# First attention of a four-layer kernel: output projection placed inside the next batch's heads, scores and exponentials in one ring of three buffers

### What is the reference?

```python
x = L0_attn_x                                   # (4, 512, 512) float32
x = x + _L0_attn_ref(_layernorm(x, axis=-1), Wq, Wk, Wv, Wo)      # the stage of the change
x = x + _L0_ffn_ref(_layernorm(x, axis=-1), w_fc, w_proj)
x = x + _L1_attn_ref(_layernorm(x, axis=-1), ...)
x = x + _L1_ffn_ref(_layernorm(x, axis=-1), ...)

def _L0_attn_ref(x, Wq, Wk, Wv, Wo):            # 16 heads of 32, 4 groups of keys and values
    q, k, v = x @ Wq.T, x @ Wk.T, x @ Wv.T      # split into heads
    att = einsum('bkgqd,bkjd->bkgqj', q, k) / sqrt(32)
    att = where(mask, att, -inf)                # causal, band of 256, and the first 4 keys
    att = softmax(att, axis=-1)
    y = einsum('bkgqj,bkjd->bkgqd', att, v)     # heads put side by side: (b, 512, 512)
    return y @ Wo.T
```

### Which lines change?

The output projection of a batch is issued in eight products a step in steps 0 to 5 of the next batch's heads, in banks 6 and 7, and added to x by VectorE in steps 2, 3, 5 and 6; only the last batch has it at its end. The first batch is taken out of the loop. x of the next batch is turned ahead of the last mix, its statistics and its normalisation are in steps 12 and 14, and the high and low parts of y have buffers of their own. Masked scores have three buffers and the exponentials overwrite them; the ring of transposed ones goes from six to five. GpSimd no longer widens the reciprocals of the row sums: TensorE reads each as 32 columns at stride zero. The two sums over the next layer's weights go from steps 6 and 12 to the projections. The mask is stored for the last two tiles alone, and the first two are read out of these.

```diff
 
+MASK_OFFSET = [256, 128, 0, 384]
+MASK_COLS = 896
+
 SCORE_PLACE = [(0, 0), (1, 0), (0, 128), (2, 0)]
 
 PT_PLACE = [(3, 0), (4, 0), (5, 0), (4, 384)]
 PT_OFFSET = [0, 512, 1024, 896]
 
 ROW_ORDER = (1, 0, 2, 3)
-PT_RING = 6
+PT_RING = 5
 R_RING = 8
+M_RING = 3
...
-        masked = sb("a_masked", [P, 2, SCORE_COLS])
-        probs = sb("a_probs", [P, 2, SCORE_COLS])
+        masked = sb("a_masked", [P, M_RING, SCORE_COLS])
+        probs = masked
         probs_t = sb("a_probs_t", [P, PT_RING, SCORE_COLS])
 
-        w_raw = masked
+        w_raw = masked[:, 0:2, :]
...
-        rowsum = sb("a_rowsum", [P, 2, TPB])
-        rinv = sb("a_rinv", [P, 2, TPB])
-        rinv_wide = sb("a_rinv_wide", [P, R_RING, TPB, HS])
+        low = sb("a_low", [P, M_RING, TPB])
+        rowsum = sb("a_rowsum", [P, M_RING, TPB])
+        rinv = sb("a_rinv", [P, R_RING, TPB])
...
-        y_hi, y_lo = xt_hi, xt_lo
+        y_hi = sb("a_y_hi", [P, GROUPS, SEQ], F32R)
+        y_lo = sb("a_y_lo", [P, GROUPS, SEQ], F32R)
...
+        OUT_STEPS, LATE_BANKS = 6, (6, 7, 6, 7)
+        ADD_AT = {2: 0, 3: 1, 5: 2, 6: 3}
+        STATS_AT, NORM_AT = 12, 14
+
         def batches(engine, batch):
 
-            with engine.Fori(0, BATCH - 1) as b:
+            batch(0, True)
+            with engine.Fori(1, BATCH - 1) as b:
                 batch(b, True)
             batch(BATCH - 1, False)
+
+        def has_previous(b):
+
+            return not (isinstance(b, int) and b == 0)
...
+                def load_piece(j):
+                    if j:
+                        sp.wait_ge(piece_summed, b * 2 + 1)
+                    else:
+                        sp.wait_ge(xn_turned, b * TPB + TPB)
+                    sp.dma_start(flat_xn, next_weights[bass.ds(b * 2 + j, 1)].rearrange("a p n -> p (a n)"))\
+                      .then_inc(piece_loaded, 16)
+
+                load_piece(0)
...
+                load_piece(1)
                 sp.wait_ge(qk_hi_ready, b * 5 + 5)
                 sp.wait_ge(qk_lo_ready, b * 5 + 5)
...
-                for h in range(HEADS):
-                    if h >= R_RING:
-
-                        pool.wait_ge(mixed, b * GROUPS + (h // PER_GROUP - 1))
-                    wait_apart(pool, rinv_ready, b * HEADS + (h + 1))
-                    pool.tensor_scalar(rinv_wide[:, h % R_RING, :, :],
-                                       rinv[:, h % 2, :].unsqueeze(2).broadcast_to([P, TPB, HS]), 1.0, None,
-                                       ALU.mult).then_inc(rinv_wide_ready, 1)
...
+                def sum_piece(n):
+                    act.wait_ge(piece_loaded, b * 32 + 16 * (n + 1))
+                    act.activation(flat_xn, flat_xn, ACT.Abs, accum_out=piece_sum[:, bass.ds(b * 2 + n, 1)])\
+                       .then_inc(piece_summed, 1)
 
                 for n, (slot, bank) in enumerate(zip((4, 0, 1, 2, 3), QK_BANKS)):
                     act.wait_ge(projected, b * PRODUCTS + (n + 1))
                     act.activation(qk_hi[:, slot, :], psum[:, bank, :], ACT.Copy).then_inc(qk_hi_ready, 1)
+                    if n == 1:
+                        sum_piece(0)
+                sum_piece(1)
...
+                    if g == 0 and has_previous(b):
+
+                        act.wait_ge(out_ready, b * TPB)
...
-                        if s >= 2:
-
-                            act.wait_ge(turned, b * HEADS + s - 1)
                         for n, i in enumerate(ROW_ORDER):
                             act.wait_ge(masked_ready, (b * HEADS + s) * TPB + n + 1)
                             o, w = SCORE_OFFSET[i], P * (i + 1)
-                            act.activation(probs[:, s % 2, o:o + w], masked[:, s % 2, o:o + w], ACT.Exp,
-                                           bias=low[:, s % 2, i:i + 1], scale=-1.0,
-                                           accum_out=rowsum[:, s % 2, i:i + 1]).then_inc(exp_ready, 1)
-                    if s in (6, 12):
-                        n = (6, 12).index(s)
-                        act.wait_ge(piece_loaded, b * 32 + 16 * (n + 1))
-                        act.activation(flat_xn, flat_xn, ACT.Abs, accum_out=piece_sum[:, bass.ds(b * 2 + n, 1)])\
-                           .then_inc(piece_summed, 1)
-                    if ends:
+                            act.activation(probs[:, s % M_RING, o:o + w], masked[:, s % M_RING, o:o + w], ACT.Exp,
+                                           bias=low[:, s % M_RING, i:i + 1], scale=-1.0,
+                                           accum_out=rowsum[:, s % M_RING, i:i + 1]).then_inc(exp_ready, 1)
+                    if ends and s < HEADS:
                         keep_y((s - 3) // PER_GROUP - 1)
-                if more:
-                    keep_x(b + 1)
-
-            keep_x(0, True)
+                    if more and s == HEADS + 1:
+                        keep_x(b + 1)
+                keep_y(GROUPS - 1)
...
                 def mask_scores(h):
 
-                    if h >= 2:
-                        dve.wait_ge(exp_ready, (b * HEADS + h - 1) * TPB)
+                    if h >= M_RING:
+                        dve.wait_ge(turned, b * HEADS + h - (M_RING - 1))
                     for n, i in enumerate(ROW_ORDER):
                         wait_apart(dve, scores_ready, (b * HEADS + h) * TPB + (1, 3, 3, 4)[n])
                         bank, c = SCORE_PLACE[i]
-                        o, w = SCORE_OFFSET[i], P * (i + 1)
-                        dve.tensor_tensor_reduce(masked[:, h % 2, o:o + w], psum[:, bank, c:c + w], mask[:, o:o + w],
+                        o, m, w = SCORE_OFFSET[i], MASK_OFFSET[i], P * (i + 1)
+                        dve.tensor_tensor_reduce(masked[:, h % M_RING, o:o + w], psum[:, bank, c:c + w], mask[:, m:m + w],
                                                  -(HS ** -0.5), -MASKED, ALU.add, ALU.min,
-                                                 low[:, h % 2, i:i + 1]).then_inc(masked_ready, 1)
+                                                 low[:, h % M_RING, i:i + 1]).then_inc(masked_ready, 1)
 
                 def invert(h):
                     dve.wait_ge(exp_ready, (b * HEADS + h + 1) * TPB)
-                    if h >= 2:
-
-                        dve.wait_ge(rinv_wide_ready, b * HEADS + h - 1)
-                    dve.reciprocal(rinv[:, h % 2, :], rowsum[:, h % 2, :]).then_inc(rinv_ready, 1)
+                    if h >= R_RING:
+                        dve.wait_ge(mixed, b * GROUPS + (h // PER_GROUP - 1))
+                    dve.reciprocal(rinv[:, h % R_RING, :], rowsum[:, h % M_RING, :]).then_inc(rinv_ready, 1)
...
+                def add_out(b, t, bank):
+                    dve.wait_ge(out_ready, b * TPB + (t + 1))
+                    tile = row(x_res, b * TPB + t)
+                    dve.tensor_tensor(tile, psum[:, bank, :], tile, ALU.add).then_inc(added, 1)
+
+                for s in range(HEADS + 3):
                     if s < HEADS:
                         mask_scores(s)
+                    if s in ADD_AT and has_previous(b):
+                        add_out(b - 1, ADD_AT[s], LATE_BANKS[ADD_AT[s]])
                     if 0 <= s - 1 < HEADS:
                         invert(s - 1)
                     if 0 <= s - 2 < HEADS:
@@ -400,19 +414,19 @@
                         keep_y_low((s - 4) // PER_GROUP - 1)
                     if s >= PER_GROUP + 3 and (s - 3) % PER_GROUP == 0:
                         normalise((s - 3) // PER_GROUP - 1)
-                    if more and s == HEADS:
+                    if more and s == STATS_AT:
                         statistics(b + 1)
-                    if more and s == HEADS + 1:
+                    if more and s == NORM_AT:
                         normalise_x(b + 1)
 
+                if more:
+                    for t in range(TPB):
+                        keep_x_low(b + 1, t)
+                normalise(GROUPS - 1)
                 keep_y_low(GROUPS - 1)
-
-                for t in range(TPB):
-                    dve.wait_ge(out_ready, b * TPB + (t + 1))
-                    tile = row(x_res, b * TPB + t)
-                    dve.tensor_tensor(tile, psum[:, 4 + t, :], tile, ALU.add).then_inc(added, 1)
-                    if more:
-                        keep_x_low(b + 1, t)
+                if not more:
+                    for t in range(TPB):
+                        add_out(b, t, 4 + t)
...
-            def turn_x(b):
-                for t in range(TPB):
+            def turn_x(b, tiles=range(TPB)):
+                for t in tiles:
...
+                if has_previous(b):
+
+                    pe.wait_ge(rinv_rows_ready, b * GROUPS)
...
                 def mix(g):
                     heads = range(PER_GROUP * g, PER_GROUP * (g + 1))
-                    pe.wait_ge(rinv_wide_ready, b * HEADS + heads[-1] + 1)
+                    pe.wait_ge(rinv_ready, b * HEADS + heads[-1] + 1)
                     if g:
                         pe.wait_ge(y_ready, b * GROUPS + g)
                     else:
```

(97 more changed lines are left out.)

### What does the profiler show before the change?

One profiled execution on the slowest core, in us unless ns is written; L12 is line 12 of the kernel. 1 busy time (PEld: TensorE's weight loads), 2 busy tenths in 40 slices (PEclk: granted clock), 3 DMA queues, 4 the chain that ended last, 5 costly groups with the idle time before them and its releaser, 6 DMA issues. The chain is left out here.

```text
span 2491.1 us, 39313 instructions
## 1 busy us (share of the span) xinstructions
PE 2191.6 (88%) x12122; PEld 1821.0 (73%) x12123; DVE 1416.3 (57%) x3144; ACT 1038.7 (42%) x2327; POOL 403.6 (16%) x488
## 2 busy tenths in 40 slices
PE   5787787489998769999999999999699799999997
PEld 4565665367776657888888888888478578788785
DVE  4645636577775556778787777787542432422421
ACT  3755738144443444444444444444421322422421
POOL 0100101243441220000000000000116022322321
PEclk9999989789999889999999999999899899999998
DMA  6130312300000101011000110000412343533432
GB/s 181 39 87 18 90 43 56 135 1 0 0 0 1 40 13 43 22 35 30 18 25 24 32 30 17 26 26 5 156 35 36 122 122 59 136 75 59 105 56 40
DMA packets 60555, 126.97 MB, mean 51 GB/s; under 512 B 16144, under 2 KB 18704, under 8 KB 56864
## 3 DMA queue, kind: packets, MB, share of 16 engines
q1 hardware_dynamic: 46816, 97.41, 13.4%
q0 software_dynamic: 13632, 28.37, 6.3%
HBM read 79.04 MB, written 22.65 MB: 41 GB/s over the span
## 5 line engine op out<-in xcount | busy, mean ns | idle before, releaser
L2483 PE MATMUL e_psum<-e_w_hi,e_xt_hi 128*128 (+1 forms) x464 | 187.8, 405 | 13.1 <-DVE e_w_lo L2372 7.2
L2483 PE MATMUL e_psum<-e_w_hi,e_xt_lo 128*128 (+1 forms) x464 | 182.9, 394 | 0.0
L2483 PE MATMUL e_psum<-e_w_lo,e_xt_hi 128*128 (+1 forms) x464 | 182.7, 394 | 0.0
L1509 ACT ACTIVATE d_probs<-d_probs,d_low 128x128 f32<-128x128 f32 (+3 forms) x256 | 142.3, 557 | 76.3 <-DVE d_low L1597 76.2
L1626 DVE SCALAR_TENSOR_TENSOR x_res<-d_psum,d_rinv,x_res 128x512 f32<-128x512 f32 x256 | 172.8, 739 | 1.1 <-PE d_psum L1644 1.1
L364 DVE CUSTOM_DVE_ANT_0 a_masked<-a_psum,a_mask 128x256 f32<-128x256 f32 (+3 forms) x256 | 114.9, 487 | 102.5 <-PE a_psum L476 95.2
L488 PE MATMUL a_psum<-ident,a_probs 128*128 128x128 f32 x640 | 94.9, 303 | 64.4 <-DVE a_probs_t L379 37.5
L309 ACT ACTIVATE a_probs<-a_masked,a_low 128x256 f32<-128x256 f32 (+3 forms) x256 | 140.5, 561 | 8.7 <-DVE a_low L364 8.7
L2461 DVE TENSOR_TENSOR e_product<-e_gated,e_psum 128x512 f32<-128x512 f32 x54 | 37.1, 687 | 186.6 <-PE e_psum L2483 186.6
L488 PEld LDWEIGHTS a_psum<-ident,a_probs 128*128 128x128 f32 x640 | 81.2, 156 | 77.1 <-ACT a_probs_t L285 51.2
L2047 POOL MEMSET e_minus_half<- 128x4 f32 x1 | 0.1, 101 | 843.2 <-POOLq L68 843.2
(11 more groups left out here) (358 smaller groups left out, 6438.9 us busy)
## 6 DMA issues: line engine op xcount, KB each, us to landing
e_raw<-d_weights_dram SPq DMA_DIRECT2D x24, 1024.0 KB, 7.6
head_raw<-c_heads_dram SPq DMA_DIRECT2D x16, 768.0 KB, 4.4
a_q_stack<-a_qk_hi SPq DMA_DIRECT2D x32, 256.0 KB, 3.7
a_xn<-b_weights_dram SPq DMA_DIRECT2D x8, 1024.0 KB, 7.0
b_raw<-b_weights_dram SPq DMA_DIRECT2D x8, 1024.0 KB, 4.9
a_q_stack<-a_qk_lo SPq DMA_DIRECT2D x16, 256.0 KB, 4.4
d_z_even<-d_z_lo SPq DMA_DIRECT2D x64, 64.0 KB, 2.0
d_z_odd<-d_z_lo SPq DMA_DIRECT2D x64, 64.0 KB, 2.0
```

Of the source, the lines that this page charges most:

```text
L1509: act.activation(part, part, ACT.Exp, bias=low[:, n.off % 2, i:i + 1], scale=-1.0, accum_out=rowsum[:, n.off % 2, i:i + 1]).then_inc(exp_r ...
L2483: ins = pe.matmul(out, a, c, start=first and i == 0, stop=last and i == 2)
```

### How long did it take before?

| | before |
|---|---|
| median of three runs | 2495.02 us (2494.61 to 2500.56) |
| profiled execution, its own time | 2492.89 us |
| its span | 2491.1 us |
| TensorE busy over the span | 88% |
| VectorE | 57% |
| ScalarE | 42% |
| GpSimd | 16% |
| granted TensorE clock over the span | 0.957 |

### Faster or slower?

The edit saved 1.5% of the run time.

| | before | after |
|---|---|---|
| median | 2494.82 us | 2460.36 us (2458.74 to 2461.36) |
| ratio | | 0.9854, 95% interval 0.9841 to 0.9868 |
| profiled execution, its own time | 2492.89 us | 2459.63 us |
| its span | 2491.1 us | 2457.8 us |

What follows compares the result with a forecast made beforehand. The first attention's heads were taken to run at the pace of a ring of engines, and everything between batches to wait for the output projection. Terms -41 + 12 - 6 + 3 = -32 us gave 2463 us, range 2445 to 2481.

Steps and rivals of the forecast that it cites:

- the next projections stop waiting for the output projection: Between batches of the first attention: output projection's 13.8 us a boundary goes at three boundaries, 41 us saved.
- the 48 products come back at 12 us over three batches: First six head steps: eight added products a step, 1.9 us, make steps 4.1 us; six steps lengthen by 4 us.
- moving the weight sums saves 6 us: Two weight sums of 1.90 us leave ScalarE's heads in each batch: 1.5 us gained from each pair, 6 us in all.
- statistics and normalisation in the heads cost 3 us: They move to head steps in which VectorE has little room: 3 us lost over three batches.
- the third score buffer, the shorter ring and the stride-zero reciprocals are even: First attention's heads: no gain or loss, as each wait that they set is met a step earlier.
- The danger that was named: Heads: products at doubled durations, 22 us a batch, hide nothing; stacked queries 4 us later in four batches; 2533 us; slower 0.03.

### Why the forecast time was met, and which of its terms were not

The main cause, by medians: with everything changed except that the output projection stays between the batches, the kernel takes 2492.0 us; with the projection in the next batch's heads, 2460.4 us. That one move is worth 31.6 us. The other parts give and take: the first batch written out ahead of the loop gives about 8 us (2487.0 us, against 2495.3 us for the kernel before measured beside it), and all remaining edits without the move lose 5.0 us of that again (2492.0 against 2487.0). Some of this loss belongs to that run's own arrangement, in which TensorE waits 0.98 us at a boundary for the last addition.

- **That the next projections stop waiting for the output projection, 13.8 us at each of three boundaries, 41 us: right in its mechanism, and the size near.** The turned x is made low behind the last mix, and the first projection follows that mix with no idle time (220.48 us, behind a mix whose last row starts at 219.72 and takes 0.83). From the third mix's reciprocals to the next projections the three boundaries take 45.5 us less. But this is not the projection's move alone: with the next batch's statistics and normalisation put back at steps 16 and 17, the same stretches are only 29.1 us shorter than before.
- **That the 48 products come back at 12 us over three batches: near.** They cost 13.9 us. Their own issue time is 48 x 0.23 x 3 = 33 us. About 10 us of it filled time in which TensorE stood idle (20.2 us idle before, 10.4 after). The other 9.5 us are missing from its busy time, which grew by 23.7 us and not by 33. This goes with the granted clock, though no run takes the two apart: in the kernel before it was 0.58 for the first 12 us of the second batch's heads; in the changed one it was 0.50 for 4.8 us, 0.88 for the next 3.8 and then 1.00. The forecast had the slow first steps in view but not that the products would shorten them. Steps are 3.6 to 3.8 us where 4.1 had been reckoned. Not in the sum were the first mix's wait on VectorE, which has the fourth addition to make (1.59, 1.60 and 1.60 us), and the first six to eight products of a batch at 0.50.
- **That moving the weight sums saves 6 us: wrong.** It saves nothing: with the sums back in the heads the kernel took 2460.06 us, the changed one 2460.36. The stretches from the second to the third mix are 2.6 us longer with the second sum in them, 1.5 of it in the last batch, which has no statistics to make. Against that the stacked queries no longer wait behind a one-megabyte load, 1.4 us in the third batch. The forecast priced the pair at 1.5 us as if the steps were ScalarE's to set. For the first sum no stretch shows who sets them, and this holds with the statistics at steps 12 and 14 only.
- **That statistics and normalisation in the heads cost 3 us: the size is off, and only one side was counted.** They cost the heads 14.3 us over three batches, and return 16.5 us at the batch ends by the profile. Put back, they gave 2461.77 us, within the scatter of the changed kernel.
- **That the third score buffer, the shorter ring and the stride-zero reciprocals are even: not told apart.** No run took them alone. With the projection at the batch's end, all of them leave no gain beside the written-out first batch. One stretch did shorten: with the statistics late again, the second to the third mix takes 14.6 us in all four batches, 11.9 us less than before. The sums' move or the third buffer does that.
- **Left out of the forecast: 8 to 10 us from code that was not edited.** With VectorE's first batch alone written out ahead of its loop, the kernel before took 2486.19 us in place of 2496.4 (0.9964); with ScalarE's, 2496.19 us (1.0). In the second attention of the kernel before, VectorE stood for its instructions, 12.3 us in five waits at one line and 8.5 us at another, with 36 instruction transfers on one queue; in the changed kernel 1.5 us and 11 transfers. A turn of the loop fell from 102.1 to 99.9 us.
- **The danger that was named, stacked queries 4 us later in all four batches, mostly did not come:** in the third batch they came 1.4 us later than with the sums in the heads, in the second and fourth by 0.1 us. And of the 48 products of a batch only the first six to eight ran at the slow pace, 0.43 us apart, where all of them had been feared to.

So 2463 us was close for a reason that is partly luck: against a kernel with the same written-out batch the change brings 26.6 us (2487.0 to 2460.4) where 32 us had been summed, and the unforeseen 8 us filled the gap that the sums left.

The Trainium skill's page "Runtime: NRT & Kernel Launch", section "Instruction fetch mechanics", says that a taken branch whose target is outside the window of two pages that an engine holds forces a fetch of that page before work goes on. The traces agree in kind: over five turns of the loop there are 25 instruction transfers and 15 waits of VectorE on "issue", 19.3 us, and none of either when the same loop starts elsewhere. The page has blocks of 16 KiB; here that queue's transfers are 0.29 MB / 36 = 8 KB each and come more than 2 us apart in these turns, so for this queue the measured size stands. Where the border lay in this stream is not shown.

### What carries over to other kernels?

Work that no later step of its own batch needs can go into a stage where the engine idles for others: here 33 us of products cost 14 us there and the boundaries became 45 us shorter. Look at the granted clock of the stretch that is to be filled, too: here some 10 of the 33 us went into idle time, and another 9.5 us were won back while the clock rose sooner. Before a term is booked for work taken off an engine, ask which engine sets that very step; a sum of 1.9 us on ScalarE was worth 1.5 us in the batch in which VectorE had no statistics to make, and 1.1 us in all in the three with them. When a layer that wasn't edited changes its time, compare the instruction queues and the waits on "issue" before looking for data effects, and write the same extra code into the kernel before, so that the edit is judged against its like.

### What did the runs show of the hardware that was not expected?

- Where a loop lies in an engine's instruction stream is worth 2 us in a turn of 100 us: 101.9 us, with 35 instruction transfers of one queue over the second attention, and 99.9 us with 12, for the same loop with the same work.
- TensorE, waiting 2.00 us for a transfer behind projections at a granted clock of 1.00 (126.0 to 142.3 us), went on at 0.50 for the next 4.8 us: products lay 0.43 us apart, then 0.23. TensorE stayed busy, and the clock was 0.88 in the next 3.8 us and 1.00 in the 15.8 us behind them; in the kernel before, where it was busy for 10.66 of the first 12.03 us, the clock was 0.58 over them.
- Behind a wait of 3.87 us the turning of x took 3.68 us at a granted clock of 0.50; with no such wait it took 1.91 us at 1.00.
- Reciprocals read at stride zero as 32 columns take TensorE no longer than widened ones: 32 such products take 1.08 us in the changed kernel and 1.08 us in the kernel before. The transposed scores are read from the buffer that the exponentials overwrote at the pace of before, ten in 1.28 us in both kernels.
